# A second copy of x with features on the partitions, in a graph kernel of two layers

**Profiler page.** One profiled execution on the slowest core, in us unless ns is written; L12 is line 12 of the kernel. 1 busy time (PEld: TensorE's weight loads), 2 busy tenths in 40 slices (PEclk: granted clock), 3 DMA queues, 4 the chain that ended last, 5 costly groups with the idle time before them and its releaser, 6 DMA issues. The chain is left out here.

```text
span 3578.9 us, 69227 instructions
## 1 busy us (share of the span) xinstructions
PE 3339.4 (93%) x16022; PEld 2487.0 (69%) x16022; DVE 2606.9 (73%) x9304; ACT 2246.9 (63%) x8065; POOL 1611.5 (45%) x1763
## 2 busy tenths in 40 slices
PE   1999989999999999999999999999999799888887
PEld 0767757777777777777777777777777576666665
DVE  4888867677677677677677677777777677777775
ACT  0666656666666666666666666666666466666665
POOL 0000065565565565565565555500000166666665
PEclk9999999999999999999999999999999899999998
DMA  3333344554555554554554433433433345555553
GB/s 126 118 141 141 141 131 160 170 167 163 169 163 167 169 167 165 168 167 165 167 167 163 157 142 146 153 141 145 154 141 146 137 138 153 159 161 160 159 161 110
DMA packets 281281, 547.31 MB, mean 153 GB/s; under 512 B 60779, under 2 KB 177355, under 8 KB 280600
## 3 DMA queue, kind: packets, MB, share of 16 engines
q1 hardware_dynamic: 182832, 404.35, 31.6%
q0 software_dynamic: 64896, 111.94, 11.0%
q10 hardware_dynamic: 33512, 30.57, 2.5%
HBM read 252.48 MB, written 300.99 MB: 155 GB/s over the span
## 5 line engine op out<-in xcount | busy, mean ns | idle before, releaser
L807 PE MATMUL ps_z<-w1s_sb,xT 128*128 128x256 f32 x3128 | 785.9, 394 | 0.0
L807 PEld LDWEIGHTS ps_z<-w1s_sb,xT 128*128 128x128 f32 x3128 | 566.3, 191 | 151.3 <-issue 89.5
L747 POOL DMA_INDIRECT got<-edge_records,e_idx x232 | 227.1, 979 | 796.6 <-DVE e_idx L966 719.6
L901 ACT ACTIVATE junk<-ps_z 128x256 bf16<-128x256 f32 x782 | 293.2, 382 | 295.8 <-PE ps_z L807 236.1
L915 ACT COPY hT<-ps_hT 128x512 f32<-128x512 f32 x391 | 223.8, 572 | 333.7 <-PE ps_hT L835 333.7
L911 ACT ACTIVATE h_tile<-ps_z,rn 128x256 f32<-128x256 f32 x782 | 327.8, 472 | 148.5 <-DVE rn L402 146.9
L807 PE MATMUL ps_z2a<-w2s_sb,hT 128*128 128x256 f32 x1568 | 390.8, 392 | 0.0
L807 PE MATMUL ps_z2b<-w2s_sb,hT 128*128 128x256 f32 x1560 | 388.8, 392 | 0.0
L1039 DVE COPY xT<-ps_xT 128x512 f32<-128x512 f32 x391 | 268.6, 687 | 116.1 <-PE ps_xT L799 115.1
L807 PEld LDWEIGHTS ps_z2a<-w2s_sb,hT 128*128 128x128 f32 x1568 | 281.9, 189 | 74.7 <-issue 44.4
L807 PEld LDWEIGHTS ps_z2b<-w2s_sb,hT 128*128 128x128 f32 x1560 | 280.5, 190 | 74.3 <-issue 44.2
(11 more groups left out here) (168 smaller groups left out, 7173.1 us busy)
## 6 DMA issues: line engine op xcount, KB each, us to landing
x_tile<-x SPq DMA_DIRECT2D x195, 512.0 KB, 4.0
h_all<-h_tile SPq DMA_DIRECT2D x195, 512.0 KB, 3.6
out<-o_tile SPq DMA_DIRECT2D x195, 512.0 KB, 2.6
self_x<-own ACTq DMA_DIRECT2D x225, 128.0 KB, 3.1
h_all<-col_out SPq DMA_DIRECT2D x225, 128.0 KB
own<-h_all SPq DMA_DIRECT2D x225, 128.0 KB
x_own<-self_x SPq DMA_DIRECT2D x225, 128.0 KB, 2.4
h_all<-zeros SPq DMA_DIRECT2D x4, 1024.0 KB, 3.9
```

The costliest lines, as they stand in the source:

```text
L747: nc.gpsimd.indirect_dma_start(got[:, q, :], None, v["recs"], bass.IndirectOffsetOnAxis(v["e_idx"][:, q:q + 1], 0)).then_inc(rec_got, 16)
L807: last = te.matmul(z[:, r, :], aT[:, r, h, :], w[:, h, :], start=False, stop=(r == 1 and h == H - 1))
L901: last = se.activation(junk1[:, r, :], ps_z1[:, r, :], ACT.Square, accum_out=ss1[:, r:r + 1])
```

**Timings so far.**

- time, median of 3: 3583.46 us (3583.1 to 3586.39)
- the profiled execution's span: 3578.9 us
- TensorE busy in matmuls (PE): 3339.4 us, 93%
- its weight loads (PEld): 2487.0 us, 69%
- VectorE (DVE): 2606.9 us, 73%
- ScalarE (ACT): 2246.9 us, 63%
- GpSimd (POOL): 1611.5 us, 45%
- DMA: 547.31 MB, mean 153 GB/s

**Reference program.**

```python
def _sage_conv(x, src, dst, Wl, bl, Wr, num_nodes):
    agg = jax.ops.segment_sum(x[src], dst, num_segments=num_nodes)
    cnt = jax.ops.segment_sum(jnp.ones((src.shape[0],), x.dtype), dst, num_segments=num_nodes)
    mean = agg / jnp.maximum(cnt, 1.0)[:, None]
    out = mean @ Wl.T + bl + x @ Wr.T
    norm = jnp.linalg.norm(out, axis=-1, keepdims=True)
    return out / jnp.maximum(norm, EPS)
...
h = _sage_conv(x, src, dst, W1l, b1l, W1r, n)
h = jax.nn.relu(h)
h = _sage_conv(h, src, dst, W2l, b2l, W2r, n)
...
x = _layernorm(x + h)
```

**Change tried.** The host hands over x a second time, transposed in tiles with features on the partitions. Each tile is loaded beside the other copy of x and feeds the first product directly; the transposes and VectorE's copy go. The first product has two PSUM banks and is issued one pair ahead, and ScalarE's and VectorE's steps are put in another order. The operands of the bias products have 128 partitions, of which 125 are zero.

```diff
-        ones3 = sb("ones3", [3, P], BF16)
+        ones3 = sb("ones3", [P, P], BF16)
...
-        bias3 = sb("bias3", [3, 2, 2, D], BF16)
+        bias3 = sb("bias3", [P, 2, 2, D], BF16)
...
+            act.wait_ge(bias_zeroed, 1)
             for r in range(2):
-                act.dma_start(bias3[:, :, r, :], bias_parts.rearrange("t (l n) -> t l n", l=2)).then_inc(bias_in, 16)
+                act.dma_start(bias3[0:3, :, r, :], bias_parts.rearrange("t (l n) -> t l n", l=2)).then_inc(bias_in, 16)
...
-            nc.gpsimd.memset(ones3[:], 1.0).then_inc(consts, 1)
+            nc.gpsimd.memset(ones3[:], 0.0).then_inc(consts, 1)
+            nc.gpsimd.memset(bias3[:], 0.0).then_inc(bias_zeroed, 1)
             pool.wait_ge(consts, 9)
+            nc.gpsimd.memset(ones3[0:3, :], 1.0).then_inc(ones_ready, 1)
+            pool.wait_ge(ones_ready, 1)
 
...
-    xT = sb("xT", [P, 2, H, P])
+    xTt = [sb(f"xT_tile{s}", [P, JT, H, P]) for s in range(SLOTS)]
...
-    ps_xT, ps_hT, ps_z1 = pb("ps_xT"), pb("ps_hT"), pb("ps_z1")
+    ps_hT, ps_z1 = pb("ps_hT"), [pb("ps_z1a"), pb("ps_z1b")]
...
             for t in range(SLOTS):
+                sp.dma_start(xTt[t][:].rearrange("p j h c -> p (j h c)"), v["xT"][t]).then_inc(xT_in[t], 16)
+            for t in range(SLOTS):
                 sp.dma_start(xt[t][:], x_sup[t]).then_inc(x_in[t], 16)
 
-            def stores(i, t, view_h, view_o, part, refill):
-
+            def stores(i, t, view_h, view_o, part, refill, refill_T):
+
+                if refill_T:
+                    sp.wait_ge(z1_made, PAIRS * i + 2 * t + 2)
+                    refill_T()
...
-            def transpose_x(i, k):
-
-                t = k // 2
+            def layer_1(i, k):
+
+                t, j = k // 2, 2 * (k % 2)
                 if k % 2 == 0:
-                    pe.wait_ge(x_in[t], 16 * i + 16)
-                pe.wait_ge(xT_copied, PAIRS * i + k)
-                for r in range(2):
-                    for h in range(H):
-                        last = te.transpose(ps_xT[:, r, h * P:(h + 1) * P],
-                                            xt[t][:, 2 * (k % 2) + r, h * P:(h + 1) * P], ident[:])
-                last.then_inc(xT_made, 1)
+                    pe.wait_ge(xT_in[t], 16 * i + 16)
+                layer(ps_z1[k % 2], xTt[t][:, j:j + 2], W["w1s_sb"], 0, z1_made)
 
...
             def step(i, k, now=None, before=None, early=False):
                 u = PAIRS * i + k
-                pe.wait_ge(xT_copied, u + 1)
-                layer(ps_z1, xT, W["w1s_sb"], 0, z1_made)
                 if k < PAIRS - 1 and not is_tail(i):
-                    transpose_x(i, k + 1)
+                    layer_1(i, k + 1)
                 elif k == PAIRS - 1:
-                    transpose_x(i + 1, 0)
+                    layer_1(i + 1, 0)
                 delayed(pe, i, k, 1, early, lambda: layer_2(i, k, (k + 1) % 2))
...
+            def squares_1(i, k):
+
+                u = PAIRS * i + k
+                act.wait_ge(z1_made, u + 1)
+                for r in range(2):
+                    last = se.activation(junk1[:, r, :], ps_z1[k % 2][:, r, :], ACT.Square, accum_out=ss1[:, r:r + 1])
+                last.then_inc(z1_squared, 1)
+                act.wait_ge(z1_squared, u + 1)
+                se.activation(rt1[:], ss1[:], ACT.Sqrt).then_inc(z1_rooted, 1)
+
+            def copy_hT(u):
+
+                act.wait_ge(hT_made, u)
+                se.copy(hT[:].rearrange("p r h c -> p (r h c)"), ps_hT[:].rearrange("p r c -> p (r c)")).then_inc(hT_copied, 1)
+
             def step(i, k, now=None, before=None, early=False):
                 u = PAIRS * i + k
+                delayed(act, i, k, 1, early, lambda: copy_hT(u))
+                act.wait_ge(z1_normed, u + 1)
+                if k % 2 == 0:
+                    act.wait_ge(h_out[k // 2], 16 * i)
+                for r in range(2):
+                    last = se.activation(ht[k // 2][:, 2 * (k % 2) + r, :], ps_z1[k % 2][:, r, :], ACT.Relu,
+                                         scale=rn1[:, r:r + 1])
+                last.then_inc(h_made, 1)
+                for block, j in beside(FINISH, k, now, before):
+                    finish(block, j)
+                delayed(act, i, k, 3, early, lambda: deviation(i, k, (k + 1) % 2))
                 for block, j in beside(MULTIPLY, k, now, before):
                     col["copy_transposed"](act, block, j)
                     col["copy_transposed"](act, block, j + 1)
+                if k < PAIRS - 1 and not is_tail(i):
+                    squares_1(i, k + 1)
+                elif k == PAIRS - 1:
+                    squares_1(i + 1, 0)
                 for block, j in beside(TURN, k, now, before):
                     col["mean"](act, block, j)
                     col["mean"](act, block, j + 1)
                     store_own(block, j)
-                act.wait_ge(z1_made, u + 1)
-                for r in range(2):
-                    last = se.activation(junk1[:, r, :], ps_z1[:, r, :], ACT.Square, accum_out=ss1[:, r:r + 1])
-                last.then_inc(z1_squared, 1)
-                act.wait_ge(z1_squared, u + 1)
-                se.activation(rt1[:], ss1[:], ACT.Sqrt).then_inc(z1_rooted, 1)
-                for block, j in beside(FINISH, k, now, before):
-                    finish(block, j)
-                act.wait_ge(z1_normed, u + 1)
-                if k % 2 == 0:
-                    act.wait_ge(h_out[k // 2], 16 * i)
-                for r in range(2):
-                    last = se.activation(ht[k // 2][:, 2 * (k % 2) + r, :], ps_z1[:, r, :], ACT.Relu, scale=rn1[:, r:r + 1])
-                last.then_inc(h_made, 1)
                 delayed(act, i, k, 1, early, lambda: squares_2(i, k, (k + 1) % 2))
-                act.wait_ge(hT_made, u + 1)
-                se.copy(hT[:].rearrange("p r h c -> p (r h c)"), ps_hT[:].rearrange("p r c -> p (r c)")).then_inc(hT_copied, 1)
-                delayed(act, i, k, 3, early, lambda: deviation(i, k, (k + 1) % 2))
                 for block, j in beside(MULTIPLY, k, now, before):
                     col["norms"](act, block, j)
 
...
+                    dve.wait_ge(x_in[t], 16 * i + 16 * (k >= 2))
...
-            def copy_xT(n):
-                dve.wait_ge(xT_made, n + 1)
-                ve.tensor_copy(xT[:].rearrange("p r h c -> p (r h c)"), ps_xT[:].rearrange("p r c -> p (r c)")).then_inc(xT_copied, 1)
+            def norm_1(u):
+
+                dve.wait_ge(z1_rooted, u + 1)
+                inverse_norm(nc, dve, rt1, q1, rn1, z1_step, u + 1, z1_normed)
 
             def step(i, k, now=None, before=None, early=False):
                 u = PAIRS * i + k
                 for block, j in beside(FINISH, k, now, before):
                     col["inverse_norms"](dve, block, j)
+                delayed(dve, i, k, 2, early, lambda: residual(i, k, k % 2))
+                delayed(dve, i, k, 3, early, lambda: normalise(i, k, (k + 1) % 2))
                 if not is_tail(i):
-                    copy_xT(u + 1)
-                dve.wait_ge(z1_rooted, u + 1)
-                inverse_norm(nc, dve, rt1, q1, rn1, z1_step, u + 1, z1_normed)
-                delayed(dve, i, k, 2, early, lambda: residual(i, k, k % 2))
+                    norm_1(u + 1)
                 for block, columns in beside(SUM, k, now, None):
                     for j in columns:
                         col["column_sum"](dve, block, j)
-                delayed(dve, i, k, 3, early, lambda: normalise(i, k, (k + 1) % 2))
 
...
+    nodes = np.asarray(x)
+    body = nodes[:NSUP * ROWS].reshape(NSUP, P, JT, H, P).transpose(0, 4, 2, 3, 1)
+    last = np.zeros((P, 2, H, P), nodes.dtype)
+    last[:, :, :, :TP] = nodes[NSUP * ROWS:].reshape(TP, 2, H, P).transpose(3, 1, 2, 0)
     arrays = {
-        "x": x, "src": src, "dst": dst,
+        "x": x, "xT": body.reshape(NSUP, P, JT * H * P), "xT_tail": last.reshape(P, 2 * H * P), "src": src, "dst": dst,
```

More of the change, by code:

```diff
@@ L51, with build_gnn @@
 RECORDS = 2
-def build_gnn(nc, x, src, dst, w1l, b1, w1r, w2l, b2, w2r, out):
+def build_gnn(nc, x, xT, xT_tail, src, dst, w1l, b1, w1r, w2l, b2, w2r, out):
     ctx = ExitStack()
@@ L177, in prepare_edges @@
     consts = sem("consts")
+    bias_zeroed = sem("bias_zeroed")
+    ones_ready = sem("ones_ready")
     dve_step = sem("dve_step")
@@ L572, in dense_and_first @@
     r_idx, r_got = sb("r_idx", [P, CB], I32), sb("r_got", [P, CB], I32)
-    ps_xT, ps_hT, ps_z1 = pb("ps_xT"), pb("ps_hT"), pb("ps_z1")
+    ps_hT, ps_z1 = pb("ps_hT"), [pb("ps_z1a"), pb("ps_z1b")]
     ps_z2 = [pb("ps_z2a"), pb("ps_z2b")]
-    x_in, h_out, o_out = sems("x_in", SLOTS), sems("h_out", SLOTS), sems("o_out", SLOTS)
-    xT_made, xT_copied, z1_made, z1_squared, z1_normed, h_made = map(
-        sem, ("xT_made", "xT_copied", "z1_made", "z1_squared", "z1_normed", "h_made"))
+    x_in, xT_in, h_out, o_out = (sems(n, SLOTS) for n in ("x_in", "xT_in", "h_out", "o_out"))
```

(16 more changed lines are left out.)

**Estimate beforehand.** The prediction took TensorE to bound the kernel: 3583 us before, less 211 for the transposes of x and 70 for the bias products, plus 25 of new waits, gave 3327 us, 8 times in 10 between 3265 and 3425.

**Effect.** Run time went down by 11.6%.

The changed kernel took 3166.02 us, median of 4 runs (3164.12 to 3169.93), against 3583.28 us before: a ratio of 0.8838, 95% interval 0.8826 to 0.8851, or 417 us less. The profiled execution spans 3167.8 us; TensorE (PE) was busy 2809.5 us of it, 89%.

What follows compares the result with a forecast made beforehand.

Steps and rivals of the forecast that it cites:

- TensorE sets the pace, and what leaves it leaves the time: Beside columns and without them: TensorE busy 593 of 600 and 400 of 400 us, so work removed there shortens the kernel.
- the fixed part of a bias product: First pass, 2 x 391 + 225 products: 0.11 us each independent of columns, up to 111 us, about two thirds counted, 70 us.
- The discount for the data type: Bias products: only about two thirds of 111 us counted, 70 us, since their operands' data type still differs from their neighbours'.
- the transposes at 0.54 us, 211 us: TensorE, each pair: the four transposes of x removed for sure, 0.54 us to the next matmul, times 391 pairs, 211 us.
- 25 us of new waits: TensorE can wait for means in some steps, ScalarE and VectorE rising above 70% of a shorter step: 25 us added.
- The means put behind the squares: ScalarE's new order: column means come behind the next pair's squares, so TensorE can wait for them; part of the 25 us.
- counting just the first: The bias saving was counted only over 2 x 391 + 225 products in the first pass, none in the second.
- the second read of x fits: DMA engines at 40 to 50%: another 102 MB of x fits, with refills asked for about two pairs ahead.
- The feared loop through three engines: ScalarE, VectorE, TensorE: TensorE waits over 0.8 us every pair; with delayed gathers, kernel near 3640 us; chance of slower 0.09.

**Why the prediction was wrong in its size.**

The prediction gave 3327 us, 3265 to 3425, and 3166 was measured: the direction was right, and so was the bottleneck in the last part of the sweep; one term of the sum was less than a quarter of its size. In what follows a bias product is the small matmul that starts each sum, low with operands of three partitions and high with 128; a pair is two blocks of 128 rows; and the columns are the gathered nodes that are worked beside the middle part of the sweep.

**Right in the last part of the sweep: TensorE sets the pace, and what leaves it leaves the time.** There, behind the columns, 156 pairs with TensorE busy throughout went from 5.35 to 4.31 us each, 162.9 us in all, with nothing given back. Ahead of the columns and beside them it holds only in part, as told below.

**Main cause of the 417 us: two parts of TensorE's work went, and the larger one was the low bias products.** With bias products of three partitions put back into the changed kernel (3362.7 us in one run, 197 more than the changed kernel's 3166.0), these 156 pairs took 0.59 us more each, 0.30 us for each of two bias products; with the transposes put back alone (3243.5 us, 78 more), 0.43 us more each. Together that is 1.02 of the 1.04 us a pair that went. Put back one at a time the two return 275 of the 417 us and not all of it, since beside the columns and ahead of them the changed kernel has room that hides a part; both put back at once was not run. Over the sweep the work that went is 1,007 x 0.30 = 302 us and 391 x 0.43 = 168 us, 470 us of TensorE's time.

**The step that failed: the fixed part of a bias product, taken as 0.11 us and counted for two thirds, 70 us; it measured 0.30 us, 302 us.** It was sized from the product's own distance to the next start. The cost lies in three distances, 0.10 us each: its own, that of the group ahead and that of the group behind. The first product stood at 1.83 us before and 1.73 after, the transposes ahead at 0.54 and 0.44; both were in the trace and looked like the price of those groups. The trace of the kernel before did hold a case to compare, three equal groups of a column's product, four matmuls of 256 columns each (L495 is the column's bias product, L835 the transposes of h):

```profile
1002.66 1.13 PE L497 MATMUL ps_col<-w1l_sb,colT 128*128 128x256 f32 x4
1003.63 1.03 PE L497 MATMUL ps_col<-w1r_sb,colT 128*128 128x256 f32 x4
1004.59 0.28 PE L495 MATMUL ps_col<-bias,ones 3*128 3x256 bf16 x1
...
1005.76 1.03 PE L497 MATMUL ps_col<-w1r_sb,colT 128*128 128x256 f32 x4
1006.62 0.60 PE L835 MATMUL ps_hT<-ident,h_tile 128*128 128x128 f32 x4
```

Right behind a low bias product the group is 0.97 us from the next start, ahead of one 0.96, and with none next to it 0.86: the 0.10 us on either side could be read off before the change. The discount for the data type was wrong too: operands of 128 partitions stay bf16 and cost nothing beside their columns, 0.22 us for 512 and 0.11 for 256. The changed kernel with bias products of 64 partitions took 3365.3 us and with three 3362.7, against 3166.0 with 128, so it is the height that differs from the neighbours' which costs. The Trainium skill says on the page TensorEngine Tiling, under Key Properties, that changing the tiling mode drains TensorE; the 0.30 us a product at 3 and at 64 partitions, and none at 128, would agree with that if the low products run in another mode than their neighbours, but no trace shows the mode or the drain, so why the height costs stays open. On the page TensorE: Matmul & The Clock Gate, under Why this matters for your kernels, the Trainium skill gives a single matmul of 32 rows the same time as one of 128; between products of 128 the measurement decides, 0.31 us to the next start with three or 64 partitions and 0.22 with 128.

**Slightly off: the transposes at 0.54 us, 211 us.** 0.10 of that was the price of the bias product behind them. Put back where high ones follow, they take 0.43 to 0.44, 168 us.

**Too small: 25 us of new waits.** Of 470 us the sweep kept about 402. Nearly all of the loss, some 64 us, lies beside columns, where 168 x 1.03 + 225 x 0.30 = 241 us were to go and 177 went. The means put behind the squares do make TensorE wait, as forecast: 0.5 to 0.7 us, 55 times, 31.6 us in the run without GpSimd's scatters, where only these are left. What the forecast did not see is GpSimd. Its loop over 32 indirect transfers took 46.7 us in a round of six pairs and eight columns, and more in some, where TensorE needs 44.0; in the kernel before a round took 54.3 us (1519.8/28), and GpSimd waited up to 15 us for its next addresses. Without the 8 scatters of a round the kernel took 3124.2 us, 42 us less, and the stage beside columns 52 us less, which is about what this loop costs. A smaller part was lost ahead of the columns, where 67 x 1.03 = 69 us were to go and 62 went: the transposes put back there, 29 us of TensorE's work, cost 0.2 us, and a pair takes 4.8 us where its work is 4.32. VectorE is busy 91 of 100 us there (from 200 to 300 us); that it holds the pace is likely, but was not tested. The second pass over the columns gained 7 us only (753.0 to 746.2), as forecast by counting just the first.

**Mostly right: the second read of x fits.** With it cut from 512 to 4 KB a tile the kernel took 3144.7 us, so it is worth 21 us, 0.6% of the time before. It makes the last scatter of some rounds land late: in 8 of 28 rounds VectorE could begin with the next records only 4.3 to 5.3 us after that scatter's issue, and with the reads cut never more than 2.8 us after it.

**The feared loop through three engines did not close.** It was to make TensorE wait over 0.8 us in every pair. In the old order it did begin to: with the bias made high in the kernel before, and all else left, the time was 3412.3 us and not the 3281 that 302 us less would give, and TensorE waited for h, 5.04 us a pair behind the columns where its work is 4.75. In the changed kernel its waits for h are 6 us in all, and with the transposes put back as well a pair took 4.76 us, no more than its work, so it is not their going that opened the loop. One product ahead with a second bank leaves ScalarE's squares and VectorE's reciprocals a whole step of time; that this is what opened the loop is argued from the order, as neither the order nor the bank was put back by itself.

Corrected sum, on the two profiled executions: 3579 - 470 + 68 - 7 - 2 = 3168 us, the span after. Here 68 is what the sweep lost of the 470, 7 is the gain of the second pass, and 2 is the sweep's earlier start (75.5 to 73.3 us). The 68 is a difference, so the sum closes by itself; 54 us of it are seen as TensorE's visible waits in the sweep, which rose from 48 to 102 us, and some 14 us were not traced.

**What to carry to other kernels.**

A short operation inside a chain of others is priced by what the chain takes with and without it: its own distance to the next start shows only a part, and the neighbours hold the rest. So compare equal groups with and without it next to them, here 0.96 and 0.97 us against 0.86. Where a kernel is like this one, give the small matmul that starts a sum the same height as the products next to it, with zeros if need be; and before counting on all of a bottleneck's time, look how far the next loop is from it, here 46.7 us of GpSimd against 44.0 of TensorE in a round.

**What was not expected of the hardware.**

A bias product of 64 partitions cost as much as one of three (3365.3 and 3362.7 us for the kernel), and one of 128 saved 0.30 us beside products of 128, although it streams the same columns. An indirect transfer of GpSimd kept it about 1.27 us from one start to the next whatever it moved (in the median of the changed kernel from 600 to 1700 us 1.25 us for a gather of records, 1.25 and 1.27 for the gathers of rows, 1.31 for a scatter of slot numbers), so that 32 of them alone were 41 us of a round.
